# One kernel for a four-layer language model: FP4 weights quantised in another stage, a three-deep gate buffer, one-hot rows a step in advance

**Profiler page.** One profiled execution on the slowest core, in us unless ns is written; L12 is line 12 of the kernel. 1 busy time (PEld: TensorE's weight loads), 2 busy tenths in 40 slices (PEclk: granted clock), 3 DMA queues, 4 the chain that ended last, 5 costly groups with the idle time before them and its releaser, 6 DMA issues. The chain is left out here.

```text
span 2686.4 us, 36051 instructions
## 1 busy us (share of the span) xinstructions
PE 2171.9 (81%) x12208; PEld 1436.7 (53%) x12209; DVE 1765.6 (66%) x3443; ACT 775.0 (29%) x1279; POOL 560.5 (21%) x491
## 2 busy tenths in 40 slices
PE   2899996799998986607778887788887999975997
PEld 1667665556665443306655555455554555574665
DVE  2788885666665446694389997899985555573332
ACT  1455551111110344573133333121211222211111
POOL 6442200010100000000266764000001000044442
PEclk9899999999999997758888887799998999966999
DMA  2110002111110001150010001000003000030110
GB/s 53 25 27 15 13 1 71 38 30 32 22 25 16 1 29 73 71 203 16 1 34 1 0 0 36 0 0 0 0 0 125 16 8 16 16 121 27 44 49 10
DMA packets 64894, 84.96 MB, mean 32 GB/s; under 512 B 12328, under 2 KB 48968, under 8 KB 64820
## 3 DMA queue, kind: packets, MB, share of 16 engines
q1 hardware_dynamic: 55300, 67.94, 7.9%
q0 software_dynamic: 9520, 16.09, 2.3%
HBM read 55.12 MB, written 23.75 MB: 29 GB/s over the span
## 5 line engine op out<-in xcount | busy, mean ns | idle before, releaser
L284 PE MATMUL ps<-work,weights_b 128*128 128x512 f32 x896 | 420.5, 625 | 30.4 <-ACT work L270 18.5
L256 POOL TENSOR_TENSOR small<-small 128x4 f32<-128x4 f32 x67 | 68.2, 1018 | 1216.1 <-DVE small L245 1216.1
L284 PE MATMUL ps<-weights_b,work 128*128 128x256 f32 x1272 | 299.2, 388 | 23.9 <-ACT work L1175 6.4
L284 PE MATMUL ps<-work 128*128 128x352 f32 (+2 forms) x944 | 277.4, 446 | 42.7 <-ACT work L1145 26.0
L284 PEld LDWEIGHTS ps<-work,weights_b 128*128 128x128 f32 x896 | 177.5, 201 | 248.3 <-issue 224.0
L284 PEld LDWEIGHTS ps<-weights_b,work 128*128 128x128 f32 x1272 | 242.1, 194 | 72.7 <-issue 20.8
L284 PEld LDWEIGHTS ps<-work 128*128 128x128 f32 (+1 forms) x944 | 177.9, 197 | 131.8 <-issue 43.1
L284 PE MATMUL ps<-work,weights_a 128*128 128x512 f32 x384 | 185.5, 643 | 14.3 <-ACT work L270 9.9
L264 PE MATMUL ps<-consts,work 128*128 128x128 f32 x512 | 78.5, 303 | 107.2 <-DVE work L1535 42.0
L284 PE MATMUL ps<-weights_a,work 128*128 128x256 f32 (+1 forms) x384 | 88.6, 388 | 90.1 <-DVE work L1626 81.8
L1677 DVE TENSOR_TENSOR_SCAN work<-ps,work 128x512 f32<-128x512 f32 x128 | 149.2, 1207 | 7.2 <-PE ps L2278 4.7
(11 more groups left out here) (352 smaller groups left out, 3800.2 us busy)
## 6 DMA issues: line engine op xcount, KB each, us to landing
work<-w SPq DMA_DIRECT2D x28, 512.0 KB, 9.1
raw_up<-work SPq DMA_DIRECT2D x24, 512.0 KB, 2.6
work<-raw_up SPq DMA_DIRECT2D x24, 512.0 KB, 3.3
work<-work SPq DMA_DIRECT2D x64, 130.0 KB, 2.9
final_rows<-residual SPq DMA_DIRECT2D x8, 512.0 KB, 2.9
weights_b<-emb,small POOLq DMA_INDIRECT x128
weights_b<-l_in SPq DMA_DIRECT2D x1, 1024.0 KB, 7.5
weights_b<-l_out SPq DMA_DIRECT2D x2, 512.0 KB, 6.5
```

Source lines behind the costliest of these rows:

```text
L256: pool.tensor_tensor(rstd, varb, minus_half, ALU.pow).then_inc(rstd_ready, 1)
L284: mm = pe.matmul(out_ap, w, x, start=(i == 0), stop=(i == len(pairs) - 1))
```

**Old kernel.**

| what | us |
|---|---|
| median of three executions | 2695.98 |
| the profiled execution's own time | 2688.51 |
| its span in the profile | 2686.4 |
| up pass, window 1011 to 1149 (138.00): PE, DVE, ACT busy | 89.42, 89.82, 69.85 |
| up pass, granted clock in that window | 0.79 |
| down pass, window 1223 to 1309 (86.00): PE, DVE, ACT busy | 85.58, 25.05, 21.84 |
| linear attention, window 1365 to 1690 (325.00): PE, DVE, ACT, POOL busy | 254.16, 299.28, 115.81, 196.10 |
| one eighth of the FP4 weights there, from its first instruction to the next after it | 1432.83 to 1438.40 |
| a 128x512 scan, a decay of that stage | 1.207 |
| experts and what is before them, window 2300 to 2686 (386.00): PE, DVE busy | 314.61, 160.30 |

**Reference program.**

```python
def _L1_ffn_ref(x, w_gate, w_up, w_down):        # W_BITS = 4, ACT_BITS = 16
    x = act_qdq(x)                               # one scale for the whole tensor: needs its maximum
    up = act_qdq(x @ lpbq_dequant(w_up).T)
    gate = act_qdq(x @ lpbq_dequant(w_gate).T)
    sig = fixed_qdq_u16(jax.nn.sigmoid(gate))
    gate = act_qdq(gate * sig)
    o = act_qdq(gate * up)
    return o @ lpbq_dequant(w_down).T

def _L2_attn_ref(...):                           # a scan over tokens
    S = r * S + (1.0 - r) * v_t k_t;  y_t = q_t S

def _L2_ffn_ref(x, w_gate, w_up, w_down):
    def fp4_quant_dequant(x):                    # blocks of 16 along the last dimension
        scale = max(|xb|) / 6.0
        return _GRID[searchsorted(_MID, |xb / scale|)] * sign(xb) * scale
    def fp4_linear(x, w):
        return fp4_quant_dequant(x) @ fp4_quant_dequant(w).T
    return fp4_linear(silu(fp4_linear(x, w_gate)) * fp4_linear(x, w_up), w_down)

def _L3_ffn_ref(h, router_w, w1, b1, w2, b2):    # 14 experts, one for each token
    assignments = argmax(x @ router_w)
    sel = (gelu(x @ w1[e] + b1[e]) @ w2[e] + b2[e])[assignments]
    return sel * weights
```

**Change tried.** The scaling of the sigmoids by 65536 goes from VectorE to ScalarE, the integer gates get three buffers instead of two, and ScalarE quantises gates two pairs ahead. The FP4 quantisation of the next layer's weights goes from the linear attention (eight times 560 columns) into the eight groups of the down pass (six times 512 columns, twice 704), with its weights loaded earlier and the down weights kept in another region. The one-hot rows of the experts' step i+1 are made as soon as the tile of step i that used the buffer is out of TensorE, ahead of the last multiply-add of that tile, instead of at the start of step i+1.

```diff
--- before.py
+++ after.py
@@ -395,8 +395,8 @@
         GS = rest[:, 0:24576].rearrange("p (g m t) -> p g m t", g=NG, m=C1)
         US = rest[:, 24576:24576 + C1 * TOK].rearrange("p (a t) -> p a t", a=C1)
         SG = regionB[:, 2048:4096].rearrange("p (a t) -> p a t", a=2)
-        GQT = regionB[:, 4096:5120].bitcast(I16).rearrange("p (a t) -> p a t", a=2)
-        SQT = regionB[:, 5120:6144].bitcast(U16).rearrange("p (a t) -> p a t", a=2)
+        SQT = regionB[:, 4096:5120].bitcast(U16).rearrange("p (a t) -> p a t", a=2)
+        GQT = regionB[:, 5120:6656].bitcast(I16).rearrange("p (a t) -> p a t", a=3)
         UQT = regionB[:, 2048:3072].bitcast(I16).rearrange("p (a t) -> p a t", a=2)
         PAIRS = C1 // 2
         NP1 = NG * PAIRS
@@ -425,7 +425,7 @@
         scales_ready = sem("scales_ready")
         raw_quantised = sem("raw_quantised")
         gates_quantised, sigmoids = signal("gates_quantised", PAIRS), signal("sigmoids", PAIRS)
-        sig_used, products, u_seen = signal("sig_used", PAIRS), signal("products", PAIRS), signal("u_seen", PAIRS)
+        sig_scaled, products, u_seen = signal("sig_scaled", PAIRS), signal("products", PAIRS), signal("u_seen", PAIRS)
         tq_ready, uq_ready, o_products = signal("tq_ready", PAIRS), signal("uq_ready", PAIRS), signal("o_products", PAIRS)
         oi_ready, oq_ready = signal("oi_ready", PAIRS), signal("oq_ready", PAIRS)
         u_spilled = [sem(f"u_spilled{r}") for r in range(PAIRS)]
@@ -478,16 +478,17 @@
         C2 = 6
         LAST = FFN2 - (C2 - 1) * P
         WU2, WG2, WD2 = cut(rest[:, 9000:14600], (KD, FFN2), (KD, FFN2), (C2, D))
-        RAW2 = regionA[:, 0:2 * C2 * D + KD * FFN2]
-        RAW2_U, RAW2_G, RAW2_D = cut(RAW2, (C2, D), (C2, D), (KD, FFN2))
-        NB2 = RAW2.shape[1] // 16 // NG
-        MB4, TB4, S4 = cut(rest[:, 27500:28952], (NB2 * 16,), (NB2 * 16,), (3 * NB2,))
+        RAW2 = regionA[:, 0:2 * C2 * D]
+        RAW2_U, RAW2_G = cut(RAW2, (C2, D), (C2, D))
+        RAW2_D, = cut(regionB[:, 2048:2048 + KD * FFN2], (KD, FFN2))
+        MB4 = rest[:, 27648:27648 + FFN2]
+        TB4, S4 = cut(XT.rearrange("p a b -> p (a b)"), (FFN2,), (3 * FFN2 // 16,))
         HB2 = rest[:, 0:2 * FFN2].rearrange("p (a b) -> p a b", a=2)
         SL2 = rest[:, 1408:1408 + 2 * FFN2].rearrange("p (a b) -> p a b", a=2)
         HTT = rest[:, 2816:2816 + 2 * C2 * P].rearrange("p (a c t) -> p a c t", a=2, c=C2)
         MB5, TB5, S5 = rest[:, 4400:5424], rest[:, 5500:6524], rest[:, 6600:6800]
         raw2_cleared, raw2_quantised, h_cleared = sem("raw2_cleared"), sem("raw2_quantised"), sem("h_cleared")
-        xq4_ready = sem("xq4_ready")
+        xq4_ready, down2_loaded = sem("xq4_ready"), sem("down2_loaded")
         silu_ready, gated_ready, h4_ready = signal("silu_ready", 4), signal("gated_ready", 4), signal("h4_ready", 4)
         silu_free = signal("silu_free", 4)
 
@@ -627,18 +628,21 @@
                 else:
                     sp.wait_ge(uq_ready.sem, uq_ready.at(0, n - PAIRS + 1))
                 sp.dma_start(up_pair(n), ud[n // PAIRS, n % PAIRS]).then_inc(u_loaded[n % PAIRS], 16)
+            sp.wait_ge(raw2_cleared, 2)
+            for dst, name in ((RAW2_U, "l2_up"), (RAW2_G, "l2_gate")):
+                sp.dma_start(dst[:, 0:C2 - 1, :], T[name][0:(C2 - 1) * P, :].rearrange("(c p) n -> p c n", p=P)) \
+                  .then_inc(w_loaded[6], 16)
+                sp.dma_start(dst[0:LAST, C2 - 1, :], T[name][(C2 - 1) * P:FFN2, :]).then_inc(w_loaded[6], 16)
+            sp.wait_ge(o_products.sem, o_products.at(0, NP1))
+            sp.dma_start(RAW2_D, T["l2_down"].rearrange("(c p) n -> p c n", p=P)).then_inc(down2_loaded, 16)
             for dst, name in ((WK2, "l2_wk"), (WQ2, "l2_wq"), (WV2, "l2_wv"), (WO2, "l2_wo")):
                 sp.dma_start(dst, T[name].rearrange("(k p) n -> p k n", p=P)).then_inc(w_loaded[5], 16)
             end_stage(sp, 5)
             sp.dma_start(VEC2, T["l2_vec"].partition_broadcast(P)).then_inc(w_loaded[5], 16)
             sp.dma_start(SAME_HEAD[0:3 * HEADS, :], T["same_head"]).then_inc(w_loaded[5], 16)
-            sp.wait_ge(raw2_cleared, 1)
-            for dst, name in ((RAW2_U, "l2_up"), (RAW2_G, "l2_gate")):
-                sp.dma_start(dst[:, 0:C2 - 1, :], T[name][0:(C2 - 1) * P, :].rearrange("(c p) n -> p c n", p=P)) \
-                  .then_inc(w_loaded[6], 16)
-                sp.dma_start(dst[0:LAST, C2 - 1, :], T[name][(C2 - 1) * P:FFN2, :]).then_inc(w_loaded[6], 16)
-            sp.dma_start(RAW2_D, T["l2_down"].rearrange("(c p) n -> p c n", p=P)).then_inc(w_loaded[6], 16)
             end_stage(sp, 6)
+            for q in range(3):
+                read_by_pe(sp, f2p, f"wd{q}", 0)
             for dst, name in ((WU3, "l3_u"), (WR3, "l3_res"), (WDT, "l3_dt"), (WO3, "l3_out")):
                 sp.dma_start(dst, T[name].rearrange("(k p) n -> p k n", p=P)).then_inc(w_loaded[7], 16)
             sp.dma_start(V3, T["l3_vec"]).then_inc(w_loaded[7], 16)
@@ -735,6 +739,10 @@
             for i, n in enumerate((1, 1, 2, 1)):
                 pool.wait_ge(partition_max, i + 1)
                 pool.partition_all_reduce(GMAX[:, 0:n], PMAX[:, 0:n], P, RMAX).then_inc(whole_max, 1)
+                if i == 2:
+                    pool.wait_ge(scales_ready, 2)
+                    for dst in (RAW2_U, RAW2_G):
+                        pool.memset(dst[:, C2 - 1, :], 0.0).then_inc(raw2_cleared, 1)
             end_stage(pool, 5)
 
 
@@ -778,7 +786,6 @@
 
             for part in range(GT):
                 key_norms(0, part)
-            pool.memset(RAW2[:, 0:2 * C2 * D], 0.0).then_inc(raw2_cleared, 1)
             decayed(l2i, 0, 0)
             with pool.Fori(0, NG // 2 - 1) as i:
                 for s in range(2):
@@ -1009,19 +1016,23 @@
                     store_xt(act, f1b, n // PAIRS + 1, "u5")
 
             def quantise_gates(n):
-                act.wait_ge(products.sem, products.at(0, n - 1))
-                act.activation(GQT[:, n % 2, :], pair(n), ACT.Copy, scale=FG).then_inc(gates_quantised.sem, 1)
+                act.wait_ge(products.sem, products.at(0, n - 2))
+                act.activation(GQT[:, n % 3, :], pair(n), ACT.Copy, scale=FG).then_inc(gates_quantised.sem, 1)
 
             keep_up(0)
             act.wait_ge(scales_ready, 1)
             quantise_gates(0)
+            quantise_gates(1)
             for n in range(NP1):
+                act.wait_ge(gates_quantised.sem, gates_quantised.at(0, n + 1))
+                act.activation(SG[:, n % 2, :], GQT[:, n % 3, :], ACT.Sigmoid, scale=SGT).then_inc(sigmoids.sem, 1)
+                act.wait_ge(products.sem, products.at(0, n - 1))
+                act.wait_ge(sigmoids.sem, sigmoids.at(0, n + 1))
+                act.activation(SQT[:, n % 2, :], SG[:, n % 2, :], ACT.Copy, scale=65536.0).then_inc(sig_scaled.sem, 1)
                 if n < NP1 - 1:
-                    quantise_gates(n + 1)
                     keep_up(n + 1)
-                act.wait_ge(gates_quantised.sem, gates_quantised.at(0, n + 1))
-                act.wait_ge(sig_used.sem, sig_used.at(0, n - 1))
-                act.activation(SG[:, n % 2, :], GQT[:, n % 2, :], ACT.Sigmoid, scale=SGT).then_inc(sigmoids.sem, 1)
+                if n < NP1 - 2:
+                    quantise_gates(n + 2)
             act.wait_ge(scales_ready, 2)
             for n in range(NP1):
                 act.wait_ge(o_products.sem, o_products.at(0, n - 1))
@@ -1567,11 +1578,9 @@
                 ch.did(v.tensor_reduce(MAX1[:, n:n + 1], pair(n), AX.X, ALU.max, apply_absolute_value=True))
 
             for n in range(NP1):
-                v.wait_ge(sigmoids.sem, sigmoids.at(0, n + 1))
-                v.tensor_scalar(SQT[:, n % 2, :], SG[:, n % 2, :], 65536.0, None, ALU.mult).then_inc(sig_used.sem, 1)
                 up_maximum(n)
-                v.wait_ge(sig_used.sem, sig_used.at(0, n + 1))
-                v.tensor_tensor(pair(n), GQT[:, n % 2, :], SQT[:, n % 2, :], ALU.mult).then_inc(products.sem, 1)
+                v.wait_ge(sig_scaled.sem, sig_scaled.at(0, n + 1))
+                v.tensor_tensor(pair(n), GQT[:, n % 3, :], SQT[:, n % 2, :], ALU.mult).then_inc(products.sem, 1)
                 if n % PAIRS == 0 and n < NP1 - PAIRS:
                     quantise_x(f1b, n // PAIRS + 1, n // PAIRS)
                 if n:
@@ -1617,6 +1626,13 @@
                     v.scalar_tensor_tensor(out=h, in0=ps, scalar=SO, in1=h, op0=ALU.mult, op1=ALU.add) \
                      .then_inc(free(f1d, f"w{j}"), 1)
 
+            def quantise_raw(g):
+                v.wait_ge(*((w_loaded[6], 64) if g < C2 else (down2_loaded, 16)))
+                v.wait_ge(raw2_quantised, g)
+                x = RAW2[:, g * 512:(g + 1) * 512] if g < C2 else RAW2_D[:, g - C2, :]
+                n = x.shape[1] // 16
+                fp4(x, MB4[:, 0:16 * n], TB4[:, 0:16 * n], S4[:, 0:3 * n], n, None).then_inc(raw2_quantised, 1)
+
             for g in range(NG):
                 if g >= 2:
```

(23 more changed lines are left out.)

**Predicted.** Four stages, four bounds: a ScalarE-VectorE ring in the up pass (-42 us), VectorE's next wait in linear attention (-10), full TensorE in the down pass (+2), one-hot waits in the experts (-9); sum -59, giving 2637 us, range 2614 to 2658.

**Effect.** Faster: a run takes 3.0% less time than it did.

The kernel after takes 2615.01 us (median of four executions, 2610.67 to 2617.71) against 2698.15 us for the kernel before beside it: ratio 0.9702, 95% interval 0.9686 to 0.9717. That is 83 us less; 59 us were forecast, and the time lies at the lower edge of the range.

The account below looks back on a forecast made before the run.

Parts of the forecast that it names:

- The up pass is a ring of two engines: Up pass: no engine is full; ScalarE waits 3.02 us for VectorE's product, VectorE's scaling 3.39 us for the sigmoid.
- Its size, 42 us: Up pass: a group of three pairs falls from 22.3 to 17 us, saving 5.3 us in eight groups: -42 us.
- What opens the ring: Up pass: quantising two pairs ahead with a third buffer opens the ring; ScalarE then sets the pace.
- The linear attention only meets its next wait: Linear attention: without FP4 work VectorE waits for the keys' squares; six groups gain 0.8 us each, last two some 5: -10 us.
- The FP4 work fits into the down pass: Down pass: about 4.6 us of FP4 fit VectorE's 4.43 us waits nearly everywhere, except at the second group: +2 us.
- The one-hot rows hold TensorE up at each step: Experts: TensorE waits 12.5 us in 14 steps for the one-hot rows; most of it goes: -9 us.
- The slower kernel that was feared: Down pass: FP4 work, some 40 us, holds up TensorE in full, up pass gains nothing: 2717 us; chance of slower 0.04.

**Why the prediction was right in direction and 22 us short.**

The forecast was 2637 us, 59 us less than before; measured were 2615 us, 83 us less and 1 us inside the range given, 2614 to 2658 us. The main cause of the 83 us is the up pass of the quantised feed-forward. With its changes alone the kernel took 2638.22 us against 2694.26, 56 us less, and the pass 120.16 us against 176.50. The FP4 move alone gave 15 us and the one-hot rows alone 11; the three medians add up to 82.

- **The up pass is a ring of two engines, each waiting for the other in turn, and not a full engine: right.** Before, ScalarE waited 66.5 us in all for products and VectorE 62.8 us for sigmoids, and every engine was busy for less than two thirds of the pass. After, ScalarE sets the pace, as forecast: it was busy for 106.69 of 118.47 us.
- **Its size, 42 us: too small; it was 58 us.** The forecast priced a group of three pairs at 17 us, between 15.3 us for ScalarE's own work and 18 us with TensorE partly at its low clock. Measured were 13.77 us in the middle of the pass, and 14.8 on average with its ends. Two pieces were wrong. First, ScalarE's own work in such a group takes 12.82 us for three pairs (1034.50 to 1047.32), not 13.8, and 0.95 us for the next input, not 1.5. Its instructions of 1.15 us start 1.03 to 1.06 us apart when nothing holds them (the quantising at 1038.94 and the sigmoid at 1039.97); only the scaling, which needs its own sigmoid, starts 1.23 us behind it. The Trainium skill, "ScalarE: Activation LUTs", section "What ACT_TABLE_LOAD costs", says that back-to-back activations overlap by about 93 ns; the trace agrees, with some 0.1 us (1.14 us long, 1.03 us apart). Second, TensorE did not restart at the low clock in each group: its pauses there shrank from 6 us and more to about 2 us, the granted clock of the pass rose from 0.79 to 0.97, and 24 matmuls took 10.54 us in seven of the eight groups, where they had taken 12.1 to 13.6 before. No run separates what the clock gave from what the open ring gave.
- **What opens the ring: the forecast named the third buffer with quantising two pairs ahead; the order of ScalarE's instructions, without the buffer, does most of it.** Before, the sigmoid of a pair stood in ScalarE's queue behind two copies and behind a quantising that waited for the product of the pair before. With only the order changed (sigmoid, copies, then the quantising two pairs ahead) and still two buffers the pass took 138.5 us and the kernel 37 us less. With the third buffer as well the pass took 123.3 us, and with the scaling on ScalarE too 120.2 us, a step that the medians do not show (2639.36 and 2638.22 us). The third buffer without the order was not run. The scaling moved by itself gave 14.5 us, since the product still released the next quantising.
- **The linear attention only meets its next wait: right.** VectorE was busy for 316.67 of 364.62 us, and without 43 us of FP4 work it waits 4.7 us a group for the squares of the keys, which come by way of TensorE and ScalarE. Groups without a long fall of the clock went from 40.3 to 39.5 us, the 0.8 us that were forecast. The last two groups gained 3.6 us in the changed kernel and 5.6 us with the FP4 move alone, against 5 forecast. The stage as a whole gained 5.7 us in the changed kernel's profile, less than the 10 forecast, as one group ran at a granted clock of 0.80 and took 43.4 us.
- **The FP4 work fits into the down pass: right, with a slip of 1 us.** The pass grew by 0.6 us, not 2. The forecast read a wait of 4.43 us before each eviction; two evictions make a group, and they waited 4.43 and 1.92 us, 6.35 together, so that the FP4 work just fits. Six groups of blocks took 4.6 us each and the two wider ones 5.7, beside 10.4 us of matmuls a group. At the second group, where 2 us of delay were forecast, the eviction came straight behind the FP4 work, at 1185.21, and still in time: the first 48 matmuls took 13.69 us instead of 10.52, and the next began at 1187.23 without a pause.
- **The one-hot rows hold TensorE up at each step: right, but 9 us was too little for 14.7.** The waits listed only the idle time behind the modelled end of the last matmul, 0.9 us a step. What went is the distance between the starts: a step fell from 14.47 to 13.40 us, 1.07 us in 14 steps. The next step's first matmul now starts at 2497.30, before the modelled end of the last one, 2495.57 + 1.89 = 2497.46. The Trainium skill, "Perfetto Trace Analysis", section "Tensor Engine Instruction (MATMUL, LD_WEIGHTS)", says that matmuls' ends in a profile are estimated and not observed; the overlap of 0.16 us fits that, but no run here shows when a matmul ends.
- **The slower kernel that was feared, with the FP4 work holding up TensorE in the down pass, did not come**: VectorE still waited for matmuls before every second eviction, 0.69 us where the blocks are 704 wide. Nor did the up pass stay as it was.

**What to carry to other kernels.**

When two engines wait for each other and neither is full, look first at the order in one engine's queue: an instruction that waits for the other engine should stand behind all that needs no such wait. Then count buffers; here the order gave 38 us of the pass and the third buffer, added to it, 15 more. Price a queue of equal instructions by the distance between their starts, and a gap on TensorE by the starts on both sides, since durations and modelled ends overlap. And before crediting a busy engine with the time of the work taken off it, look for the instruction that comes next on it and when its input is ready: here 43 us of work gave back 15 us of the median (9 to 17).

**What the runs showed of the hardware.**

TensorE's clock falls in some groups of the linear attention and not in others, with the FP4 work in them or without. In the six profiles with the work there, 21 of 30 groups (five a profile, from the middle of the stage) took 40.3 to 40.7 us (at granted clocks of 0.84 to 0.98), eight took 41.2 to 41.6 us (at 0.83 to 0.87), and one 45.5 us at 0.71. In the two without it, seven of ten took 39.5 to 39.9 us (at 0.84 to 1.00), and the others 41.2 us at 0.87, 43.4 us at 0.80 and 45.6 us at 0.70. A group's mean clock does not give its time, as 39.5 us at 0.85 stands beside 41.2 us at 0.87. The long group with the work in it is from the kernel with the one-hot rows alone:

```profile
1505.32:1550.78 45.46, 35.06 (x309) 24.75 (x308) 38.87 (x60) 13.01 (x26) 27.23 (x19) 0.71 0.00 0
```

Two neighbouring groups of the kernel after:

```profile
1366.74:1406.26 39.52, 32.55 (x321) 21.22 (x320) 33.40 (x52) 16.34 (x32) 27.28 (x19) 0.95 0.00 1
1406.26:1449.66 43.40, 35.06 (x315) 23.55 (x314) 33.76 (x54) 14.96 (x30) 27.23 (x18) 0.80 0.00 0
```

In the second TensorE had paused 3.30 us for the key rows, and the 32 x 256 queries that followed took 2.09 us for 16 instead of 1.15. What sets such a fall off in one group and not in the next was not tried.
